# A four-layer transformer kernel: norms moved into the producing stages, router ranks by row, state scan and attention fronts rewritten

## The diff under test

The norms of L0 FFN, L1 attention, L1 FFN, L2 attention and L2 FFN move into the stages that write X. The routers compare logits row by row. The scan's state update is one operation per head, and the skip term `D*x` becomes two TensorE products. The attention fronts treat q before k where head scales exist, the value bias is added by GpSimd, the last head's stores are split over two queues, and one copy in the local attention moves to the middle of the exponentials. Small weights are loaded a stage earlier.

```diff
+class RowNorm(Stage):
+    def moments(self, dve, c):
+        for t in range(4 * c, 4 * c + 4):
+            nc.vector.bn_stats(self.stats[:, t, :], self.g.X[:, t, :]).then_inc(self.stats_ready, 1)
+        for t in range(4 * c, 4 * c + 4):
+            dve.wait_ge(self.stats_ready, t + 1)
+            nc.vector.bn_aggr(self.mv[:, t, :], self.stats[:, t, :]).then_inc(self.moments_ready, 1)
+    def root(self, act, first, end):
+        act.wait_ge(self.moments_ready, 4 * end)
+        self.nc.scalar.activation(self.std[:, 4 * first:4 * end], self.mv[:, 4 * first:4 * end, 1], ACT.Sqrt,
+                                  bias=1e-5).then_inc(self.std_ready, 1)
+    def normalise(self, dve, first, end):
+        ...
+        for t in range(4 * first, 4 * end):
+            nc.vector.tensor_scalar(self.xn[:, t, :], self.g.X[:, t, :], self.mv[:, t, 0:1], self.rstd[:, t:t + 1],
+                                    ALU.subtract, ALU.mult).then_inc(self.xn_ready, 1)
 # last head of the attention cores
-                store_head(sp, g, h, oh[b], o_stored[b])
+                store_head(sp, g, h, oh[b], o_stored[b], range(NC) if h < H - 1 else range(2))
+            act.wait_ge(o_copied, H)
+            store_head(act, g, H - 1, oh[(H - 1) % 2], o_stored[(H - 1) % 2], range(2, NC))
 # attention_front, with head scales: all chunks of q, then all of k
-                c, which = n // 2, n % 2
+                c, which = chunk(n)
 # project_add: after each chunk's add
+                if norm:
+                    dve.wait_ge(added, c + 1)
+                    norm.moments(dve, c)
+                    if c:
+                        rows(c - 1)
 # l1_experts
+                    if c == NC - 1 and e == E - 1:
+                        norm.normalise(dve, 0, NC - 1)
+                norm.moments(dve, c)
+            norm.normalise(dve, NC - 1, NC)
 # the last stage of L0 FFN
             for c in range(NC - 3, NC):
                 add_out(c)
+                if c == NC - 3:
+                    dve.wait_ge(out_added, 1)
+                    norm.moments(dve, 0)
+                dve.wait_ge(out_added, c + 1)
+                norm.moments(dve, c)
+                if c == NC - 2:
+                    norm.normalise(dve, 0, NC - 1)
+            norm.normalise(dve, NC - 1, NC)
 # router
-            chain(tt(gt[:], other, this, ALU.is_gt))
-            chain(tt(eq[:], other, this, ALU.is_equal))
-            chain(tt(eq[:], eq[:], tri[:].unsqueeze(1).broadcast_to([P, NT, E, E]), ALU.mult))
-            chain(tt(gt[:], gt[:], eq[:], ALU.add))
+            for i in range(E):
+                if i:
+                    ins = tt(gt[:, :, i, 0:i], L[:, :, 0:i], L[:, :, i:i + 1].broadcast_to([P, NT, i]), ALU.is_ge)
+                if i < E - 1:
+                    ins = tt(gt[:, :, i, i + 1:E], L[:, :, i + 1:E], L[:, :, i:i + 1].broadcast_to([P, NT, E - 1 - i]), ALU.is_gt)
+            chain(ins)
             chain(nc.vector.tensor_reduce(rank[:], gt[:], AX.X, ALU.add))
 # scan, VectorE
+            dve.wait_ge(loaded, 16 * (NH + 2))
+            for k in range(2):
+                nc.vector.tensor_scalar(skips[:, k, :], g.ident[:], skip[:, k:k + 1], None, ALU.mult).then_inc(skips_built, 1)
-                tt(nxt, state[b][:], wide(tot, c), ALU.mult).then_inc(s_step, 1)
-                dve.wait_ge(s_step, 2 * c + 2)
-                tt(nxt, nxt, psB[b][:, P:P + DI].rearrange("p (h d) -> p h d", h=NH), ALU.add).then_inc(s_step, 1)
+                for h in range(NH):
+                    ins = nc.vector.scalar_tensor_tensor(out=state[1 - b][:, h, :], in0=state[b][:, h, :], scalar=tot[:, c, h:h + 1],
+                                                         in1=psB[b][:, P + h * HP:P + (h + 1) * HP], op0=ALU.mult, op1=ALU.add)
+                ins.then_inc(s_step, 1)
-                tt(x, x, skip[:].unsqueeze(2).broadcast_to([P, NH, HP]), ALU.mult).then_inc(y_step, 1)
-                dve.wait_ge(y_step, YS * c + 3)
-                tt(y, y, x, ALU.add).then_inc(y_step, 1)
 # scan, TensorE
+                for k in range(2):
+                    mm(psY[b][:, k * P:(k + 1) * P], F[:, k, cs], skips[:, k, :], start=True, stop=False, skip_group_check=True)
+                    for h in range(2 * k, 2 * k + 2):
+                        mm(psY[b][:, h * HP:(h + 1) * HP], E[b][:, h, :], xdt[b][:, h, :], start=False, stop=True,
+                           skip_group_check=True)
 # local attention, ScalarE
                     for h in range(BH):
+                        if h == BH // 2 and n >= 3:
+                            o_out(n - 3)
                         nc.scalar.activation(prob[n % 3][:, at(h):at(h) + P], psS[n % 2][:, at(h):at(h) + P], ACT.Exp,
```

More of the change, by code:

```diff
@@ L81, in __init__ @@
         self.pick = self.sb("pick", [HD, 2, 3, P], BF16)
[L82 to L86, removed]
-        self.picks = 17 if halves else 7
[L89 to L97, removed]
+        self.ones_set, self.picks_made, self.picked, self.filled, self.stored = [
+            self.sem(n) for n in ("ones_set", "picks_made", "picked", "filled", "stored")]
+        self.picks = 17 if halves else 7
     def set_ones(self):
@@ L335, in query_block, with store_head @@
 def query_block(kind, at):
     return at % 4 * 4 + at // 4 if kind == "causal" else at
[L341 to L345, removed]
+def store_head(eng, g, h, oh, stored, chunks=range(NC)):
+    if 0 in chunks:
+        eng.dma_start(g.den[h * HD:(h + 1) * HD, :], oh[HD::32, :].rearrange("c (s j) -> c s j", j=SEG)).then_inc(stored, 16)
+    for c in chunks:
+        eng.dma_start(g.CT[h * HD:(h + 1) * HD, c * CH:(c + 1) * CH], oh[32 * c:32 * c + HD, :]).then_inc(stored, 16)
@@ L1255, in attention_front, with chunk, split @@
     if head_scales:
-        hs = first.hs
+        hs = weights.hs
         nrm, dn = st.sb("nrm", [P, 2, SEG]), st.sb("dn", [P, 2, SEG])
         gather = st.sb("gather", [P, P // H, P])
-        psN = st.ps("psN")
+        psN = [st.ps(f"psN{i}") for i in range(2)]
         gathered = st.sem("gather_built")
-    def split(dve):
+    def chunk(n):
+        return (n % NC, n // NC) if head_scales else (n // 2, n % 2)
+    def split(dve, both=range(2)):
         for half in range(2):
             if head_scales:
-                dve.wait_ge(scaled, NC * (half + 1))
+                dve.wait_ge(scaled, NC * both[0] + 2 * (half + 1))
             else:
@@ L1270, in split @@
             for step in range(4):
-                for which in range(2):
+                for which in both:
                     sem, f, r = part_step[which], qk[which][:, cols], rest[which][:, cols]
@@ L1297, in _, with norms @@
         def _(pe):
+            def norms(which):
+                pe.wait_ge(squared, NC * (which + 1))
+                for i in range(P // H):
+                    ins = nc.tensor.matmul(psN[which][:, 0:SEG], gather[:, i, :],
+                                           rest[which][:, i * SEG:(i + 1) * SEG], start=i == 0,
+                                           stop=i == P // H - 1, skip_group_check=True)
+                ins.then_inc(norm2_ready, 1)
             pe.wait_ge(w_loaded, w_count)
             for n in range(2 * NC):
-                c, which = n // 2, n % 2
+                c, which = chunk(n)
                 if n >= 4:
@@ L1312, in _ @@
                 out = psQ[t // 4][:, t % 4 * P:(t % 4 + 1) * P]
-                ins = nc.tensor.matmul(out, g.XnT[:, t * P:(t + 1) * P], w[:, 2, :], start=True, stop=not has_bias,
+                ins = nc.tensor.matmul(out, g.XnT[:, t * P:(t + 1) * P], w[:, 2, :], start=True, stop=True,
                                        skip_group_check=True)
-                if has_bias:
-                    ins = nc.tensor.matmul(out, g.ones[0:1, :], first.bvr[:], start=False, stop=True, skip_group_check=True)
                 ins.then_inc(v_projected, 1)
             if head_scales:
[L1319 to L1327, removed]
+                norms(1)
                 for n in range(2 * NC):
-                    c, which = n // 2, n % 2
+                    c, which = chunk(n)
                     if n >= 4:
@@ L1333, in _ @@
                         pe.wait_ge(v_ready, n + 1)
+                    pe.wait_ge(factor_step, 3 * (which + 1))
                     for i in range(CH // SEG):
@@ L1357, in _ @@
             if head_scales:
-                act.wait_ge(norm2_ready, 2)
-                nc.scalar.activation(nrm[:].rearrange("p a j -> p (a j)"), psN[:], ACT.Sqrt).then_inc(norm_ready, 1)
+                for which in range(2):
+                    act.wait_ge(norm2_ready, which + 1)
+                    nc.scalar.activation(nrm[:, which, :], psN[which][:, 0:SEG], ACT.Sqrt).then_inc(norm_ready, 1)
             first.fill(act, psF)
@@ L1384, in _ @@
                     nc.vector.tensor_tensor(f, f, psQ[n % 4][:], ALU.mult).then_inc(scaled, 1)
-            split(dve)
+                    if c == NC - 1:
+                        split(dve, (which,))
+            else:
```

(126 more changed lines are left out.)

176 lines of the change are left out of this document (114 added, 62 removed).

## The computation

```python
def _layernorm(x, axis=-1, eps=1e-05):
    m = jnp.mean(x, axis=axis, keepdims=True)
    v = jnp.var(x, axis=axis, keepdims=True)
    return (x - m) / jnp.sqrt(v + eps)
x = x + _L0_attn_ref(_layernorm(x), ...)   # window attention, 16 heads, and a latent mix
x = x + _L0_ffn_ref(_layernorm(x), ...)    # FP4 linears
x = x + _L1_attn_ref(_layernorm(x), ...)   # full attention
x = x + _L1_ffn_ref(_layernorm(x), ...)    # router over 8 experts, top 2
x = x + _L2_attn_ref(_layernorm(x), ...)   # causal attention, q and k scaled by their norms
x = x + _L2_ffn_ref(_layernorm(x), ...)    # two layers of local attention and a gated FFN
x = x + _L3_attn_ref(_layernorm(x), ...)   # state-space scan in 16 chunks of 128 tokens
x = x + _L3_ffn_ref(_layernorm(x), ...)    # router over 16 experts, top 2

# router: the two largest logits per token keep their softmax weight
_, idx = jax.lax.top_k(logits, K)
# scan, per chunk
Y = Y_diag + Y_off
y = (Y + D[None, None, :, None] * x) * silu(z)
```

## Baseline

| what | value |
|---|---|
| median of 3 runs | 2922.65 us |
| the profiled execution's own time | 2918.76 us |
| its span | 2917.0 us |
| PE busy | 2414.2 us (83%) |
| DVE busy | 1881.6 us (65%) |
| ACT busy | 1565.4 us (54%) |
| POOL busy | 622.6 us (21%) |
| mean granted TensorE clock | 0.898 |

### Its profile

How to read it: one execution, slowest core, us unless ns; L and a number is a source line. 1 busy time by engine, 2 the same in 40 slices (tenths; PEclk the granted TensorE clock), 3 DMA queues, 4 the chain that set the end, 5 groups by cost and what they waited for, 6 DMA issues and landing times. The chain is left out here.

```text
span 2917.0 us, 44543 instructions
## 1 busy us (share of the span) xinstructions
PE 2414.2 (83%) x15642; PEld 1122.9 (38%) x15642; DVE 1881.6 (65%) x2699; ACT 1565.4 (54%) x3161; POOL 622.6 (21%) x1192
## 2 busy tenths in 40 slices
PE   6976566899999999679986999999678887856568
PEld 3543343122222222257663333332347546534423
DVE  4644666899999998121126777774675385468577
ACT  2552452488888888533331677767257367442221
POOL 1770000000000000000010122221375084104246
PEclk7997776799999999989996999999789999988789
DMA  2320003211111110000002222220110000010000
GB/s 74 82 51 0 8 0 101 60 46 48 39 34 49 48 35 15 4 1 1 1 4 76 71 63 59 72 63 13 42 33 2 10 25 2 1 28 3 1 0 15
DMA packets 61977, 93.41 MB, mean 32 GB/s; under 512 B 25108, under 2 KB 37431, under 8 KB 61756
## 3 DMA queue, kind: packets, MB, share of 16 engines
q1 hardware_dynamic: 54108, 86.06, 11.0%
q10 hardware_dynamic: 7648, 4.50, 0.8%
HBM read 75.81 MB, written 10.49 MB: 30 GB/s over the span
## 5 line engine op out<-in xcount | busy, mean ns | idle before, releaser
L861 DVE TENSOR_REDUCE l1a_core_mpart<-l1a_core_psA 128x1 f32<-128x1024 f32 x512 | 601.4, 1220 | 66.9 <-PE l1a_core_psA L778 66.9
L845 ACT ACTIVATE l1a_core_prob<-l1a_core_psB 128x512 f32<-128x512 f32 x1024 | 552.0, 597 | 128.4 <-PE l1a_core_psB L791 126.7
L1203 ACT ACTIVATE l2a_core_prob<-l2a_core_psB 128x384 f32<-128x384 f32 (+3 forms) x656 | 304.4, 527 | 154.1 <-PE l2a_core_psB L1141 148.6
L1226 DVE TENSOR_REDUCE l2a_core_mpart<-l2a_core_psA 128x1 f32<-128x1024 f32 (+4 forms) x352 | 292.0, 879 | 57.6 <-PE l2a_core_psA L1125 56.1
L802 PE MATMUL l1a_core_psV<-l1a_core_prob,l1a_core_vh 128*32 128x512 f32 x2048 | 273.6, 606 | 0.1
L791 PE MATMUL l1a_core_psB<-l1a_core_qh,l1a_core_kh 75*128 75x512 bf16 x640 | 193.6, 384 | 0.8 <-ACT l1a_core_prob L845 0.8
L1157 PE MATMUL l2a_core_psV<-l2a_core_prob,l2a_core_vh 128*32 128x256 f32 (+3 forms) x1856 | 174.8, 431 | 0.5
L1982 DVE SCALAR_TENSOR_TENSOR X<-l1e_psO,W,X 128x128 f32<-128x128 f32 x128 | 36.0, 344 | 202.9 <-PE l1e_psO L1939 202.9
L1971 ACT ACTIVATE l1e_h<-l1e_psH,l1e_w_b 128x512 f32<-128x512 f32 x128 | 88.0, 689 | 137.2 <-PE l1e_psH L1932 137.2
L1070 POOL TENSOR_SCALAR_AFFINE_SELECT l2a_core_prob<-l2a_core_prob 128x128 f32<-128x128 f32 x256 | 74.1, 293 | 335.0 <-ACT l2a_core_prob L1203 331.1
L1939 PEld LDWEIGHTS l1e_psO<-l1e_w_w,l1e_h 128*128 128x128 f32 x1024 | 118.7, 192 | 13.4 <-issue 13.4
(11 more groups left out here) (703 smaller groups left out, 4451.4 us busy)
## 6 DMA issues: line engine op xcount, KB each, us to landing
l2f_tab<-in_rotary SPq DMA_DIRECT2D x32, 128.0 KB, 2.1
l0a_core_qh<-qparts SPq DMA_DIRECT2D x36, 96.0 KB
l0a_core_kh<-kparts SPq DMA_DIRECT2D x36, 96.0 KB
l1a_core_qa<-qparts SPq DMA_DIRECT2D x32, 96.0 KB
l1a_core_ka<-kparts SPq DMA_DIRECT2D x32, 96.0 KB
l2a_core_qa<-qparts SPq DMA_DIRECT2D x32, 96.0 KB
l2a_core_ka<-kparts SPq DMA_DIRECT2D x32, 96.0 KB
l1a_core_qh<-qparts SPq DMA_DIRECT2D x30, 96.0 KB
```

The costliest lines, as they stand in the source:

```text
L845: nc.scalar.activation(prob[u % (2 * PER_KB)][:], psB[u % 3][:], ACT.Exp, scale=scale).then_inc(b_exped, 1)
L861: nc.vector.tensor_reduce(mpart[:, n // 2, n % 2:n % 2 + 1], psA[i % 2][:], AX.X, ALU.max).then_inc(a_freed, 1)
L1203: nc.scalar.activation(prob[n % RING][:, 0:cols], psB[n % 3][:, 0:cols], ACT.Exp, scale=scale).then_inc(b_exped, 1)
L1226: ins = nc.vector.tensor_reduce(mpart[:, place, part:part + 1], psA[i % 2][:, lo * P:hi * P], AX.X, ALU.max)
```

## Measured

Faster: a run takes 2.9% less time than it did.

The kernel now takes 2840.8 us (median of 4 runs, 2835.31 to 2842.6) where the kernel before takes 2920.85 us beside it. The ratio is 0.9714, with a 95% interval of 0.9696 to 0.9732: 80 us less, where 46 us were forecast and 66 us was the most that the range held.

What follows compares the result with a forecast made beforehand. Barriers separate stages, so each part counts only within its own stage. Norms 18, routers 13, scan 10, fronts 3, split stores 3.5 and copy 1.5 us made 49 together; less 4 for the clock, 2877 us, range 2857 to 2896.

Steps and rivals of the forecast that it cites:

- The moved copy: Local attention's copy of the attention output, moved ahead of the fifth exponential: 1.5 us gained, an estimate.
- the strongest way to a slower kernel: Copy stalls ScalarE 1.5 us in each of 32 local-attention iterations, TensorE and clock hold scan: about 2932 us; slower 0.02.
- all the fronts: Attention fronts, all together: 3 us gained, an estimate.
- The scan: L3 scan: shorter state update and two skip operations gone from VectorE, TensorE becomes the limit; 10 us gained.
- the term of the period: Scan loop: about 0.8 us a chunk gained, as two added TensorE products take part of its wait on the state.
- VectorE's wait for the loads at the start: Scan's start: VectorE now waits for the loads, some 3 us lost.
- the theory held before the runs: Scan: gain mostly from the state product no longer behind GpSimd; skip back on VectorE gives 2841 to 2848 us.
- The norms: Norms moved into producer stages: 7 us L1 attention, 6.5 L2 attention, 1.5 each in three projection stages; sum 18 us.
- The routers: Row-by-row comparisons: 10.5 us plus 0.5 for the hidden exponential, 2 us from the 8-expert router; sum 13 us.
- The split stores: Last head's stores split over two queues in the attentions: 3.5 us gained, an estimate.
- The 4 us taken off for the clock: Whole kernel: a lower granted clock where TensorE gets denser takes 4 us off the gain.

## Looking back

### Why the forecast of 2877 us was too high by 36 us

The main cause of the outcome lies in three places, and together they hold some 55 us of the 80: one copy in L2's two local attentions (20 to 25 us, where 1.5 were forecast), the scan (23 us, where 10 were) and the bias products in L0's front (10 to 14 us, which had no term). In the first TensorE stood for the copy, in the second VectorE stood behind GpSimd and carried the skip term, and in the third TensorE worked through extra products ahead of work that the stage waited for. With that copy alone put back behind the eighth exponential, the changed kernel went from 2841 to 2859 us (20 us by the ratios); with it alone moved in the kernel before, that one went from 2923 to 2899 us.

**The moved copy (forecast 1.5 us, measured 20 to 25).** This is the step that failed most: it was entered as an estimate, without following who waits for the copy. ScalarE makes eight exponentials a chunk; the copy of the attention output stood behind the eighth and now stands ahead of the fifth. ScalarE is busy as long either way (67.4 and 67.2 us in the first local attention). But TensorE may start the next value product only when the copy has emptied the accumulator, and in its program the next transposes, the output product and the next scores stand behind that product. TensorE waited 24.5 us for the copy before, 2.5 us after, and ScalarE in turn waited up to 2.4 us a chunk for the maxima of late scores. The period of a chunk fell from 4.97 to 4.30 us, 21 us over 32 chunks. With the copy one exponential earlier than at the end, the kernel took 2854 us and the wait was 18.4 us: the place of the copy sets the size. The forecast even named the move as the strongest way to a slower kernel, by 1.5 us in each of 32 turns; it went the other way.

**L0's front (no term in the forecast, measured 10 to 14 us).** The forecast gave 3 us to all the fronts, without a working, and left out that the value bias leaves TensorE. In the kernel before, 16 products of the values alternated with 16 products of a one-row bias, and took from 31.8 to 51.3 us; the picking of the first head's operands stood behind them. In the changed kernel the 16 products of the values take 3.7 us. Two things made the pairs dear: at the full granted clock a pair took 0.83 us, where a product of the values alone takes 0.23, and from 36.7 us on the granted clock was 0.50 (1.2 GHz), with TensorE busy throughout, and a pair took 1.45 us. Not all of it came back, as the picking then waited 3.6 us for VectorE. With the bias put back alone the kernel took 2850.68 us, 11 more. In the kernel before a record of the one-row product took 0.431 us in the mean and one of the 128-row product 0.432 (two records a product). That fits the Trainium skill, "TensorE: Matmul & The Clock Gate", section "Why this matters for your kernels", whose table says that a single matmul over 32 rows takes the time of one over 128. The reordered front of L2 gave 2.0 us.

**The scan (forecast 10 us, measured 23).** The mechanism was right and the term of the period was mis-sized. VectorE was the limit, the state product stood behind GpSimd (1.48 us in the median, where 0.42 was its own time), and TensorE became the limit after. But the forecast gave 0.8 us a chunk, and the period fell from 5.31 to 3.60 us, so 1.71 us. Before, TensorE was busy 3.89 us of the 5.31; the forecast took off its wait for the state (1.3 us a chunk) and put the two added products on top. All of its idle time went, 1.42 us, and its busy time did not grow but fell by 0.29 us a chunk. The added products were cheap: at a granted clock of 1.00 TensorE was busy 3.33 us a chunk without them (the skip term back on VectorE) and 3.52 with them. And the granted clock in the loop rose from 0.89 to 0.98. VectorE's wait for the loads at the start was forecast at 3 us and cost 4.1: the first output operation came 12.4 us after the stage's first product, against 8.3 before.

The two halves are not additive. With the skip term back on VectorE the period is 4.65 us, with the two-operation state 3.97, so moving the skip alone, with the row buffer free earlier, gives 1.34 us a chunk, fusing the state alone 0.66 us, and both together 1.71. The skip is the larger half, against the theory held before the runs. What of it is the earlier buffer was not tried. Taking one stalled operation away can hand the stall to the next: the skip product took 0.83 us in the mean once the state product was gone, where it had taken 0.42.

The Trainium skill, "SBUF — State Buffer", section "Who interferes with whom", says that a VectorE instruction with two inputs in SBUF (the on-chip memory) contends with a GpSimd instruction that reads SBUF, that one with at most one such input does not, and that the order of issue decides who blocks. The trace agrees for VectorE: the product of two on-chip operands took 1.49 us when it began 0.17 us after GpSimd's, 0.42 us when it began 0.21 us before, and the fused operations, with one input in PSUM, took 0.85 us for four in the middle of GpSimd's 1.37. GpSimd's own operation showed no wait when it came second (1.33 us against 1.38).

**The norms (forecast 18 us, measured 17 in the two traces, some 15 of them clear).** L1 attention's gave 5.4 of 7 us and L2 attention's 7.3 of 6.5; the three in projection stages gave 2.0, 0.3 and 2.0 of 1.5 each. The first 2.0, in L0, is not clear: that stretch took 100.1 and 97.1 us in two profiles of the code before, and 96.0 to 101.7 in six of the code after.

**The routers (forecast 13 us, measured 14.2).** 11.1 and 3.1 us. The 16-expert comparisons went from 18.6 to 9.6 us, where about 8 were forecast: the short ones were cheaper than that, but four of them took about 1.05 us each beside GpSimd, which the forecast had not seen. The rank sum of 4.42 us stays. Another 2 us of that stretch went ahead of the comparisons, where no term was; no run isolated them.

**The split stores (forecast 3.5 us, measured about 3).** From the start of the last copy to the next stage's first operation L1's attention took 6.31 us before and 5.39 after, so 0.9 us; the two other cores give 1.1 each; no run isolated them.

**The 4 us taken off for the clock.** No run shows a lower granted clock where TensorE gets denser. The whole kernel's mean granted clock went from 0.898 to 0.900, and in the scan's loop, where TensorE went from 73% busy to all the time, from 0.89 to 0.98. The stretches in the other direction stand in parts whose code hardly changed. The 6.4 us in L0's core are within what the same code varied by, 10 us. Of the 4.5 us in L1's attention some 1.3 stand between the first product of the stage that normalises the heads and the output product (7.1 and 6.6 us in two profiles before, 8.1 to 8.5 in six after), for a reason that was not sought; the part before that took 757.0 to 760.7 us in six profiles of the changed code and 756.5 and 757.5 before.

### What to carry to other kernels

When an operation moves in an in-order program, price the wait of the engine that needs its result, around the whole ring, and not the operation itself: a 0.6 us copy held 20 us and more. When an engine stops being the limit, the new period is set by the next engine's own work per turn. Take its busy time, not its time less one of its waits, and expect it to shrink when the work packs closer and the granted clock rises: TensorE needed 3.89 us a turn at 0.89 before and 3.60 at 0.98 after, with two products more. Read every hunk of a large diff for products that go, small ones too: here a one-row product took as long as a full one.

### What the runs showed of the hardware that was not expected

- The same code in L0's attention core took 150.8, 154.0, 157.3, 157.7, 159.1 and 160.8 us in six profiled kernels, at granted clocks of 0.98, 0.91, 0.89, 0.89, 0.89 and 0.91. The clock goes with most of it, but 154.0 and 160.8 us stand at the same mean clock. A difference of stage times of this size, from one profile each, shows nothing; a period over many turns is steadier: the local attention's was 4.28 to 4.31 us in all five kernels with the copy before the fifth exponential.
- A stall between VectorE and GpSimd can alternate from turn to turn: with the two-operation state the product took 1.49 us in one chunk and 0.42 in the next, mean 0.94 over the 16. The mean alone would be misread as a slower operation.
